# Context chunks three and four by indirect transfers that skip what the mask drops

## What was changed

SyncE issues the first two places of both halves. The third and fourth places of both halves are issued by GpSimd as indirect transfers, each with a list of 128 line numbers in the context; a number beyond the bound is skipped. For the columns all 128 numbers of a chunk are pushed beyond the bound if the chunk has no kept position, for the rows each position that the mask drops. The lists come from two more matmuls and four more VectorE operations in the chain at the start. Since skipped lines leave what was in the buffer, ScalarE first clears those places of both buffers. TensorE waits for both halves together. The causal mask is built for 4 tiles instead of 16 heads and read with a broadcast.

```diff
+            SURE = FEW // 2
+            AWAY = 2.0 ** 17
+            ctx_rows = ctx_both.rearrange("c p (two d) -> (c p two) d", two=2)
...
-            def load_chunks(eng, j, half, part):
-                for c in range(FEW):
-                    n = (HB * j + half) * NCH + c
-                    r = eng.value_load(order[0:1, n:n + 1], min_val=0, max_val=BC - 1)
-                    eng.dma_start(cbuf[j % 2][:, half, c, part * D:(part + 1) * D],
-                                  ctx_both[bass.ds(r, 1), :, part * D:(part + 1) * D].rearrange("a p n -> p (a n)")
-                                  ).then_inc((ld_rows if part else ld_cols)[j % 2][half], 16)
+            def load_sure(sp, j, part):
+                for c in range(SURE):
+                    for half in range(HB):
+                        n = (HB * j + half) * NCH + c
+                        r = sp.value_load(order[0:1, n:n + 1], min_val=0, max_val=BC - 1)
+                        sp.dma_start(cbuf[j % 2][:, half, c, part * D:(part + 1) * D],
+                                     ctx_both[bass.ds(r, 1), :, part * D:(part + 1) * D].rearrange("a p n -> p (a n)")
+                                     ).then_inc(ld_sure[part][j % 2], 16)
+            def load_kept(j, part):
+                for c in range(SURE, FEW):
+                    for half in range(HB):
+                        n = (HB * j + half) * NCH + c
+                        nc.gpsimd.indirect_dma_start(
+                            cbuf[j % 2][:, half, c, part * D:(part + 1) * D], None, ctx_rows,
+                            bass.IndirectOffsetOnAxis(ap=ctx_row[:, part, n:n + 1], axis=0),
+                            bounds_check=2 * BC * P - 1, oob_is_err=False).then_inc(ld_kept[part][j % 2], 16)
+            def wait_chunks(pe, j, part):
+                pe.wait_ge(ld_sure[part][j % 2], 16 * SURE * HB * (j // 2 + 1))
+                pe.wait_ge(ld_kept[part][j % 2], 16 * (FEW - SURE) * HB * (j // 2 + 1))
...
-                    pool.wait_ge(order_ready, 2)
-                    load_chunks(pool, 0, 1, 0)
+                    pool.wait_ge(order_ready, 3)
+                    pool.wait_ge(cleared, HB)
+                    load_kept(0, 0)
                     for j in range(NT):
                         if j + 1 < NT:
                             if j >= 1:
                                 pool.wait_ge(scores_done, HB * j)
-                            load_chunks(pool, j + 1, 1, 0)
+                            else:
+                                pool.wait_ge(cleared, 2 * HB)
+                            load_kept(j + 1, 0)
                         if j >= 2:
                             pool.wait_ge(pv_done, j - 1)
-                        load_chunks(pool, j, 1, 1)
+                        load_kept(j, 1)
+                    for part in range(2):
+                        for b in range(2):
+                            pool.wait_ge(ld_kept[part][b], 16 * (FEW - SURE) * HB * (NT // 2))
...
                 def _(act):
+                    act.wait_ge(zeroed, 2)
+                    for b in range(2):
+                        for half in range(HB):
+                            nc.scalar.activation(cbuf[b][:, half, SURE:FEW].rearrange("p c n -> p (c n)"),
+                                                 rsum[:, 0, 0:1].broadcast_to([P, (FEW - SURE) * 2 * D]),
+                                                 ACT.Copy).then_inc(cleared, 1)
...
+                    nc.vector.tensor_scalar(first_row[:, 1], mrow[:], -AWAY, AWAY + 1.0, ALU.mult, ALU.add
+                                            ).then_inc(kept_copies, 1)
...
+                    vec.wait_ge(kept_copies, 2)
+                    nc.vector.scalar_tensor_tensor(out=first_row[:, 1], in0=first_row[:, 1], scalar=1.0, in1=k_index,
+                                                   op0=ALU.mult, op1=ALU.add).then_inc(kept_copies, 1)
+                    nc.vector.scalar_tensor_tensor(out=first_row[:, 0], in0=place[:, 2:3].broadcast_to([BC, P]), scalar=AWAY,
+                                                   in1=k_index, op0=ALU.mult, op1=ALU.add).then_inc(kept_copies, 1)
...
+                    vec.wait_ge(rows_done, 1)
+                    nc.vector.tensor_copy(ctx_row[:], bank[:, 5, 0:2 * BC].rearrange("p (t n) -> p t n", t=2)
+                                          ).then_inc(order_ready, 1)
...
+                    pe.wait_ge(kept_copies, 4)
+                    for part in range(2):
+                        ins = nc.tensor.matmul(bank[:, 5, part * BC:(part + 1) * BC], first_row[:, part], sel[:],
+                                               start=True, stop=True)
+                    ins.then_inc(rows_done, 1)
...
-                        for half in range(HB):
-                            pe.wait_ge(ld_cols[j % 2][half], 16 * FEW * (j // 2 + 1))
+                        wait_chunks(pe, j, 0)
...
+                        wait_chunks(pe, j, 1)
                         for half in range(HB):
-                            pe.wait_ge(ld_rows[j % 2][half], 16 * FEW * (j // 2 + 1))
```

More of the change, by code:

```diff
@@ L103, in build_program @@
         early = ExitStack()
-        causal = early.enter_context(nc.sbuf_tensor("causal", [P, HEADS, S], F32))
+        causal = early.enter_context(nc.sbuf_tensor("causal", [P, NT, S], F32))
         LATE = GROUP - 3 * D * KD // WE
@@ L183, in build_program @@
             k_batch = kc[:, 3 * BC + P + NT:3 * BC + P + NT + B]
+            k_index = kc[:, NCONST - 2 - P:NCONST - 2]
             k_row = kc[:, NCONST - 2:NCONST - 1]
@@ L195, in build_program @@
             order = sbp("order", [1, BC], I32)
+            first_row = sbp("first_row", [BC, 2, P])
+            ctx_row = sbp("ctx_row", [P, 2, BC], I32)
             more_n = sbp("more_n", [1, NT], I32)
@@ L206, in build_program @@
             ld_w, ld_wf = sem("ld_w"), sem("ld_wf")
-            ld_cols = [[semp(f"ld_cols{b}_{half}") for half in range(HB)] for b in range(2)]
-            ld_rows = [[semp(f"ld_rows{b}_{half}") for half in range(HB)] for b in range(2)]
-            ident_ready, zeroed = semp("ident_ready"), semp("zeroed")
+            SURE = FEW // 2
+            AWAY = 2.0 ** 17
+            ctx_rows = ctx_both.rearrange("c p (two d) -> (c p two) d", two=2)
+            ld_sure = [[semp(f"ld_sure_{what}{b}") for b in range(2)] for what in ("cols", "rows")]
+            ld_kept = [[semp(f"ld_kept_{what}{b}") for b in range(2)] for what in ("cols", "rows")]
+            ident_ready, zeroed, cleared = semp("ident_ready"), semp("zeroed"), semp("cleared")
             causal_ready = semp("causal_ready")
@@ L214, in build_program @@
             order_done, order_ready = semp("order_done"), semp("order_ready")
+            rows_done = semp("rows_done")
             scores_done, max_ready, nmax_ready = semp("scores_done"), semp("max_ready"), semp("nmax_ready")
@@ L269, in _ @@
                     sp.wait_ge(order_ready, 2)
-                    load_chunks(sp, 0, 0, 0)
+                    load_sure(sp, 0, 0)
                     for j in range(NT):
@@ L276, in _ @@
                                 sp.wait_ge(scores_done, HB * j)
-                            load_chunks(sp, j + 1, 0, 0)
+                            load_sure(sp, j + 1, 0)
                         if j >= 2:
                             sp.wait_ge(pv_done, j - 1)
-                        load_chunks(sp, j, 0, 1)
+                        load_sure(sp, j, 1)
                         if j:
@@ L311, in _ @@
                                                 compare_op=ALU.is_ge, fill=-NEG_CAUSAL, base=0,
-                                                pattern=[[0, HEADS], [-1, S]],
+                                                pattern=[[0, NT], [-1, S]],
                                                 channel_multiplier=1).then_inc(causal_ready, 1)
@@ L385, in _ @@
                     counts = load_counts(vec)
-                    vec.wait_ge(order_ready, 3)
+                    vec.wait_ge(order_ready, 4)
                     def maxima(j):
@@ L441, in _ @@
                     counts = load_counts(pe)
-                    pe.wait_ge(order_ready, 3)
+                    pe.wait_ge(order_ready, 4)
                     pe.wait_ge(xT_ready, NT)
@@ L631, in softmax @@
                             in0=bank[:, 0:4, 0:NT * S].rearrange("p r (j k) -> p r j k", j=NT), scalar=SC_HEAD,
-                            in1=causal[:].rearrange("p (r j) k -> p r j k", r=RG), op0=ALU.mult, op1=ALU.add).then_inc(hs_read, 1)
+                            in1=causal[:].unsqueeze(1).broadcast_to([P, RG, NT, S]), op0=ALU.mult, op1=ALU.add).then_inc(hs_read, 1)
                         vec.wait_ge(hs_read, g + 1)
@@ L1569 @@
         bi[:, None] == np.arange(B)[None, :],
+        2 * (P * np.arange(B * NCH)[:, None] + np.arange(P)[None, :]),
         np.arange(B * NCH)[:, None],
```

## What the kernel has to compute

```python
x = x + _L0_xattn_ref(_layernorm(x, axis=-1), ctx_2048, mask_BxS2_bk0)

def _L0_xattn_ref(hidden_states, memory_tokens, memory_mask):
    scores = jnp.einsum('bsd,bmd->bsm', hidden_states, memory_tokens) * scale
    scores = jnp.where(memory_mask[:, None, :], scores, neg_inf)
    attn = jax.nn.softmax(scores, axis=-1)
    readout = jnp.einsum('bsm,bmd->bsd', attn, memory_tokens)
    ...
```

## Baseline

| what | us |
|---|---|
| median of 3 runs (lowest, highest) | 419.44 (418.43, 423.51) |
| profiled execution, its own time | 424.17 |
| span in the trace | 422.5 |
| TensorE matmul busy | 367.3 (87%) |
| VectorE busy | 218.8 (52%) |
| ScalarE busy | 168.5 (40%) |
| GpSimd busy | 160.1 (38%) |
| HBM read, written | 97.56 MB, 17.01 MB |

### One profiled run, no edit

How to read it: one execution, slowest core, us unless ns; L and a number is a source line. 1 busy time by engine, 2 the same in 40 slices (tenths; PEclk the granted TensorE clock), 3 DMA queues, 4 the chain that set the end, 5 groups by cost and what they waited for, 6 DMA issues and landing times.

```text
span 422.5 us, 9349 instructions
## 1 busy us (share of the span) xinstructions
PE 367.3 (87%) x2983; PEld 281.2 (67%) x2984; DVE 218.8 (52%) x587; ACT 168.5 (40%) x352; POOL 160.1 (38%) x191
## 2 busy tenths in 40 slices
PE   1358686599999798899998999999999999999966
PEld 1255552244554645469987998898999899999622
DVE  3401231403563236446887665565666656664575
ACT  1211020313333131635555555555555556676300
POOL 1534223300000000335765556566666656665300
PEclk9998897879999689899999999999999999999999
DMA  7999946499501821016999999999989883225796
GB/s 254 306 382 362 349 146 230 155 422 414 243 2 50 287 89 50 31 50 227 334 314 308 313 325 332 306 314 318 311 323 315 302 306 108 71 79 184 243 392 233
DMA packets 34223, 103.28 MB, mean 244 GB/s; under 512 B 8398, under 2 KB 8630, under 8 KB 33786
## 3 DMA queue, kind: packets, MB, share of 16 engines
q1 hardware_dynamic: 21210, 77.41, 52.0%
q0 software_dynamic: 12960, 25.20, 17.8%
HBM read 97.56 MB, written 17.01 MB: 271 GB/s over the span
## 4 chain that ended last, share of the span: by engine, by line
PE 35%; DMA 11%; issue 5%; POOL 4%; DVE 2%; ACT 1%; POOLq 0%; DVEq 0%; ACTq 0%
PE bank L1065 19%; DMA gathered<-tokens,idx 8%; PE bank L1072 6%; PE bank L1044 4%; POOL rows L1034 2%; DMA places<-rows 2%; PE bank L1422 2%; PE bank L1018 2%; POOL gathered L1029 2%; DMA rows<-eo,idx 1%; PE bank L1451 1%; DVE idx L1025 0%; DVE hid L1333 0%; ACT sil L1402 0%; DVE dn_lo L1343 0%
## 5 line engine op out<-in xcount | busy, mean ns | idle before, releaser
L1065 PE MATMUL bank<-slotT,places 128*128 128x112 f32 x1008 | 127.2, 280 | 1.1 <-ACT slotT L1412 0.5
L1065 PEld LDWEIGHTS bank<-slotT,places 128*128 128x128 f32 x1008 | 117.5, 192 | 2.2 <-issue 1.2
L1029 POOL DMA_INDIRECT gathered<-tokens,idx x65 | 65.2, 1003 | 67.3 <-DVE idx L1025 36.8
L1034 POOL DMA_INDIRECT rows<-eo,idx x65 | 66.9, 1029 | 27.4 <-issue 23.7
L1333 DVE TENSOR_TENSOR hid<-sil,bank 128x112 f32<-128x112 f32 x65 | 17.7, 272 | 66.4 <-ACT sil L1402 66.3
L1407 ACT ACTIVATE eo<-bank 112x512 f32<-112x512 f32 x65 | 38.8, 597 | 26.5 <-PE bank L1072 26.5
L1343 DVE TENSOR_TENSOR dn_lo<-places,dn_hi 128x512 fp32r<-128x512 f32 x63 | 43.3, 687 | 0.0
L1402 ACT ACTIVATE sil<-bank 128x112 f32<-128x112 f32 x65 | 17.1, 264 | 60.8 <-PE bank L1065 60.8
L1007 DVE TENSOR_TENSOR pick<-slot,posp 128x448 bf16<-128x448 bf16 x64 | 39.4, 616 | 0.9 <-DVE over_slot L1263 0.9
L1397 ACT ACTIVATE dn_hi<-places 128x512 fp32r<-128x512 f32 x63 | 39.7, 630 | 0.0
L1044 PEld LDWEIGHTS bank<-ident,gathered 112*128 112x128 f32 x260 | 29.8, 141 | 14.8 <-DMA gathered<-tokens,idx 7.5
(11 more groups left out here) (197 smaller groups left out, 470.8 us busy)
## 6 DMA issues: line engine op xcount, KB each, us to landing
places<-in_w_expert SPq DMA_DIRECT2D x63, 768.0 KB, 7.5
places<-rows SPq DMA_DIRECT2D x7, 1024.0 KB, 7.3
cbuf<-in_ctx_both SPq DMA_DIRECT2D x16, 256.0 KB, 6.0
cbuf<-in_ctx_both POOLq DMA_DIRECT2D x16, 256.0 KB, 5.9
places<-in_ctx_both SPq DMA_DIRECT2D x16, 256.0 KB, 6.1
places<-in_ctx_both POOLq DMA_DIRECT2D x16, 256.0 KB, 5.9
places<-in_w_qkv SPq DMA_DIRECT2D x2, 1536.0 KB, 7.5
last<-in_w_expert SPq DMA_DIRECT2D x2, 768.0 KB, 20.7
```

The lines of the kernel that those rows point to most:

```text
L1029: return nc.gpsimd.indirect_dma_start(gathered[0:slots, b], None, tokens, bass.IndirectOffsetOnAxis(ap=idx[0:slots, u, 0:1], axis=0), boun ...
L1034: return nc.gpsimd.indirect_dma_start(rows, bass.IndirectOffsetOnAxis(ap=idx[0:slots, u, 1:2], axis=0), eo[0:slots, b], None, bounds_check ...
L1065: ins = nc.tensor.matmul(bank[:, 2 + b, half * SL:(half + 1) * SL], gate_w(w, half, k), slotT[:, b, k], start=(k == 0), stop=(k == KD - 1))
```

## Expected

The prediction took transfers to bound the kernel in cross attention, with all sixteen DMA engines busy from 21 to 43.5 us. It summed 419.4 - 11.5 (bytes) + 1 (start) + 3 (GpSimd's pace) = 412 us, range 404 to 420 us.

## Timing with the edit

Change in run time: -1.2%.

The changed kernel takes 416.39 us as the median of 15 runs (410.53 to 421.97), the kernel before 420.45 us (416.03 to 426.32, 15 runs). The ratio is 0.9875, with an interval of 0.9838 to 0.9913: 5.3 us of 420.45.

What follows compares the result with a forecast made beforehand.

Steps and rivals of the forecast that it cites:

- within 2%: Outcome class for the whole kernel's time: changed by no more than 2% either way; chance 0.51.
- bytes over bandwidth: In cross attention, 4.3 MB not fetched at 358 to 384 GB/s saves 11 to 12 us, building up in tiles 1 to 3.
- cost of the new issuing: Ahead of and during the context transfers: 1 us for added start operations plus 3 us for slower indirect issuing on GpSimd.
- later start: Ahead of the first transfer: two matmuls and four small vector operations add about 1 us.
- GpSimd's pace: Over 32 transfers, 1.6 us each instead of 1.15 adds 15 us; waits for buffers absorb most, leaving 3 us.
- the stage's gain reaches the end: After cross attention's last readout at 77 us: everything waits for it, so a gain there should reach the end.
- The scalar engine's clears: On the scalar engine: four clears of 2,048 elements, some 9 us in all, where that engine is idle.
- The strongest way to slower: Each indirect transfer occupies GpSimd about 2.2 us; readout slips some 13 us, kernel about 432 us; slower by over 2%: 0.09.

## Afterwards

### Why the prediction was right in direction and off in size

The forecast was 412 us, 7.4 us less than 419.4; measured were 416.39 us and a ratio of 0.9875, 5.3 us less. The time lies in the range of 404 to 420 us, and "within 2%", the likeliest of the three, came. Two of its terms were off in opposite directions, the gain by about 4 us and the cost by about 2 us; that the sum came so near owes something to that.

**The main cause: 4.31 MB of context are not fetched.** The prediction named this cause. With the same indirect transfers fetching every line the kernel took 422.37 us, a ratio of 1.0051 (1.0009 to 1.0093); with the dropped lines skipped 0.9875 (0.9838 to 0.9913). The skipped lines are worth 1.76%, 7.4 us (some 5 to 10 us by both intervals); everything else in the change together costs 2.1 us.

**The step that was mis-sized: bytes over bandwidth.** The sum counted the 4.3 MB at 358 to 384 GB/s as 11 to 12 us; they gave 7.4 us. It took it that transfers bind throughout, as full DMA engines from 21 to 43.5 us before had suggested. But full engines are not yet what TensorE waits for: behind the first scores its waits in the kernel before are 12.8 us of stops for which the profile shows no cause ("issue"), and none that a transfer of the context is seen to end (one may land unseen during a stop). With every line fetched the new way these stops are 11.8 us, with the lines skipped 7.2 us; the last readout comes 3.4 us earlier with it (70.98 instead of 74.38 us), which is about half of the 7.4 us; where the rest arises the single traces do not show. The stops go with fetches of instructions: without the code blocks that the engines jump over, the changed kernel has three such fetches instead of nine in its first 80 us, and TensorE has no such stop left, in the kernel before 0.6 us. Why fewer bytes of context shorten them is open; that the fetches come sooner on emptier DMA engines would fit, but no run shows it. And with fewer bytes the engines are full no longer: from 31 to 43.5 us they are busy 0.70 of the time at 219 GB/s. Leaving out another 2.2 MB, all that was left of the third and fourth places in tiles 1 to 3, brought the last readout only 3.0 us forward (68.00 instead of 70.98 us) where full engines would make it 6 us.

**The cost of the new issuing was over-stated.** 1 us for a later start and 3 us for GpSimd's pace were added. Every line fetched the new way costs 2.1 us (0.4 to 3.9) over the old way, whatever the smaller causal mask gives included. GpSimd's pace is 1.30 us a transfer, not 1.6: the gap between two is 0.30 us, not the 0.60 us of direct ones. The later start is seen in the traces, the first scores beginning at 22.26 us instead of 21.02 us, but 1.2 us between single traces prove little.

**That the stage's gain reaches the end fits the runs, but the two traces do not show it.** The last readout moved by 6.1 us in them, the first score product of the self attention by 5.0 us (92.74 for 97.72 us), the end only by 2.3 us (420.2 for 422.5 us); the whole time by all runs moved by 5.3 us. The part behind the last readout took from 343.3 to 351.1 us in the eight traces of this case, more than what is to be explained. The scalar engine's clears, 3.71 us for the first pair and 3.69 us for the second, were over at 9.41 us, before GpSimd's first transfer at 10.34 us, which waited for the vector engine; so they were off the path as forecast.

**What was not seen at all: without the jumps the bytes are worth nothing that can be measured.** The engines, GpSimd aside, jump over blocks of code for a fifth and later chunk of a sequence, which these inputs never run. SyncE stands still for 6.1 us before it issues tile 3's columns, and in the kernel before the DMA engines, full until 48 us, stood at 0.44 from 52 to 62 us. With those blocks taken out the kernel before got faster by 0.77% (0.9923, 0.9867 to 0.9979), and the change gave nothing more (0.9946, 0.9894 to 0.9999): the last readout came at 69.25 us and 69.23 us, and with every line fetched at 68.36 us. So the change and the removal of the blocks do not add up; in these runs the gain of the skipped lines is there only where the stops are. What keeps them from adding up is partly shown: without the jumps SyncE issues the second half of the qkv weights at 54 us, among the last tile's rows; with these weights held back until the rows had landed, the last readout came at 64.17 us, and TensorE's wait of 3.75 us and the products' 6.60 us at the lower clock became none and 3.65 us. Whether that is worth time at the end stays open: the ratio of 0.9788 has an interval up to 0.9882.

The strongest way to slower, GpSimd occupied for 2.2 us by each transfer, did not come: it was 1.30 us with the gap. But its pace is not free everywhere: with the blocks taken out TensorE waited 2.71 us for tile 1's rows, which GpSimd was still issuing until 39.4 us.

### What to carry to other kernels

Full DMA engines do not show that an engine waits for them: read what ends the waits of the engine that has to go on. Saved bytes are worth bytes over bandwidth only as far as those waits end with transfers; here 7.4 us came of 11 to 12. Before fetching less, look for stops that the profile puts to nothing, and for stretches in which the DMA engines run dry: in this kernel taking out the blocks behind them gave 0.77% and left nothing for the smaller transfers to gain. To price a change with a gain and a cost in it, run it once with the gain switched off by one constant: here 5.3 us came apart into a gain of 7.4 us and a cost of 2.1 us.

### What the runs showed of the hardware

- An indirect transfer of 128 lines occupied GpSimd for 1.00 us, the first four for up to 1.9 us, and was followed by 0.30 us, whether its lines were fetched or skipped; a direct one of the same size cost 0.54 us and 0.60 us.
- Skipped lines moved no context but still counted as packets: 12,960 in the software queue with 25.20 MB and with 20.89 MB.
- Blocks of code that are never run were not free: with them TensorE had stops without a shown cause of up to 4.5 us at a time, 12.8 us in all in the kernel before and 7.2 us in the changed one; taking the blocks out left 0.6 us and none, and cut the instruction fetches of the changed kernel's first 80 us from nine to three.
- After waits of 2.7 to 3.8 us for rows TensorE ran a part or all of the next 16 products at the lower of its two levels (granted clock 0.50 from 63 to 66 us in the changed kernel without the blocks): they took 5.28 to 6.60 us instead of 3.65 us, so such a wait cost up to 3 us more than its own length.
